# Attention phase: the context maxima moved behind the key maxima, and the next weights' copies moved into unit 2

**Trace summary.** How to read it: one execution, slowest core, us unless ns; L and a number is a source line. 1 busy time by engine, 2 the same in 40 slices (tenths; PEclk the granted TensorE clock), 3 DMA queues, 4 the chain that set the end, 5 groups by cost and what they waited for, 6 DMA issues and landing times. The chain is left out here.

```text
span 1498.3 us, 22308 instructions
## 1 busy us (share of the span) xinstructions
PE 1301.3 (87%) x8410; PEld 800.2 (53%) x8421; DVE 1008.0 (67%) x1794; ACT 784.7 (52%) x1019; POOL 718.5 (48%) x326
## 2 busy tenths in 40 slices
PE   5959999999999999999999999979999667679118
PEld 4735555555555555555555555537666545468018
DVE  6256677676677677677566666674687599466984
ACT  5225555555555555555455555546455545448753
POOL 3406767766766767767766667652100234101000
PEclk9979999999999999999999999999999789999559
DMA  5440000000000000000000000004000100000001
GB/s 209 178 131 1 16 17 1 16 17 1 16 16 1 16 16 1 16 16 1 16 16 1 16 16 1 1 25 165 1 1 1 35 1 2 1 0 0 0 0 57
DMA packets 38171, 39.15 MB, mean 26 GB/s; under 512 B 2606, under 2 KB 34714, under 8 KB 38068
## 3 DMA queue, kind: packets, MB, share of 16 engines
q1 hardware_dynamic: 38068, 37.75, 7.6%
HBM read 26.49 MB, written 11.12 MB: 25 GB/s over the span
## 5 line engine op out<-in xcount | busy, mean ns | idle before, releaser
L625 POOL TENSOR_TENSOR att_acc<-att_acc,att_probs 128x1024 f32<-128x1024 f32 (+1 forms) x224 | 541.1, 2415 | 80.5 <-ACT att_probs L681 46.0
L753 DVE TENSOR_REDUCE att_mx<-att_side 128x1 f32<-128x512 f32 x528 | 339.6, 685 | 57.2 <-PE att_side L871 50.8
L681 ACT ACTIVATE att_probs<-att_sc 128x1024 f32<-128x1024 f32 x256 | 262.2, 1025 | 117.5 <-PE att_sc L927 113.4
L939 PE MATMUL att_po<-att_probs,att_v 128*64 128x512 f32 (+1 forms) x1152 | 268.4, 601 | 0.0
L620 POOL TENSOR_TENSOR att_acc<-att_probs 128x1024 f32<-128x1024 f32 x32 | 76.4, 2388 | 216.8 <-ACT att_probs L681 216.8
L939 PEld LDWEIGHTS att_po<-att_probs,att_v 128*64 128x64 f32 (+1 forms) x1152 | 74.2, 136 | 134.9 <-issue 119.2
L871 PE MATMUL att_side<-att_kh,att_qh 64*128 64x512 f32 x528 | 126.5, 465 | 17.1 <-DVE att_mx L753 12.6
L779 DVE SCALAR_TENSOR_TENSOR res_x<-att_side,att_o_inv,res_x 128x256 f32<-128x256 f32 x264 | 115.6, 479 | 30.9 <-PE att_side L910 20.6
L927 PE MATMUL att_sc<-att_qh,att_kh 64*128 64x512 f32 (+1 forms) x576 | 128.2, 430 | 1.0 <-ACT att_probs L681 1.0
L927 PE MATMUL att_sc<-att_qh,att_kl 64*128 64x512 f32 (+1 forms) x576 | 117.8, 394 | 0.0
L927 PE MATMUL att_sc<-att_ql,att_kh 64*128 64x512 f32 (+1 forms) x576 | 116.6, 390 | 0.0
(11 more groups left out here) (325 smaller groups left out, 2605.9 us busy)
## 6 DMA issues: line engine op xcount, KB each, us to landing
v_scratch<-val_vs SPq DMA_DIRECT2D x16, 512.0 KB
att_v<-v_scratch SPq DMA_DIRECT2D x16, 512.0 KB
moe_raw<-w_upT SPq DMA_DIRECT2D x2, 1408.0 KB, 10.0
res_x<-x SPq DMA_DIRECT2D x4, 512.0 KB, 5.9
moe_raw<-w_downT SPq DMA_DIRECT2D x2, 1024.0 KB, 6.3
out<-res_x SPq DMA_DIRECT2D x4, 512.0 KB, 3.1
att_qm<-att_maxrow SPq DMA_DIRECT2D x66, 2.0 KB
wv_raw<-L_xattn_Wkv SPq DMA_DIRECT2D x1, 1024.0 KB
```

What stands on the lines that cost most here:

```text
L625: nc.gpsimd.tensor_tensor(a[0:rows, :, :], a[0:rows, :, :], slot[0:rows, :, :], ALU.add).then_inc(acc_done, 1)
L681: nc.scalar.activation(dst, src, ACT.Exp).then_inc(exp_done, 1)
L753: nc.vector.tensor_reduce(mx[:, 4 * head + tile, half:half + 1], bank[:, :], AX.X, ALU.max).then_inc(side_done, 1)
L939: last = pe.matmul(po[rows_of[h], :], v[j // 2][0:rows, t, rows_of[h]], pr[0:rows, h, :], start=(t == 0), stop=(t == NKT - 1), skip_group_ ...
```

**Timings so far.**

| what | value |
|---|---|
| time, median of 3 (lowest to highest) | 1502.29 us (1500.07 to 1502.39) |
| the profiled execution: time, span | 1500.07 us, 1498.3 us |
| TensorE matmuls, busy share of the span | 1301.3 us, 87% |
| VectorE, ScalarE, GpSimd | 1008.0, 784.7, 718.5 us |
| attention, 344 to 459 us: TensorE busy, granted clock | 112.13 of 115 us, 1.00 |
| the same stretch: VectorE, ScalarE, GpSimd | 80.49, 63.06, 80.61 us |
| TensorE idle before the matmuls of L871 (max), the whole program | 17.1 us, of it 12.6 for L753 |
| one copy of `weights` (L639), 36 in all, 128 x 256 | 399 to 416 ns |

**Computes.**

```python
def _L0_xattn_ref(x, latents, mask, g1, b1, g2, b2, Wq, Wkv, Wout):
    xn = layer_norm(x, g1, b1)                 # x: the context, 77 rows
    ln_lat = layer_norm(latents, g2, b2)       # 1024 rows
    q = ln_lat @ Wq
    kv = jnp.concatenate([xn, ln_lat], axis=1) @ Wkv
    k, v = jnp.split(kv, 2, axis=-1)
    ...                                        # 16 heads of 64
    weight = jnp.einsum('bhld,bhnd->bhln', q * scale, k * scale)
    weight = jnp.where(full_mask[:, None, None, :], weight, neg)
    weight = jax.nn.softmax(weight, axis=-1)
    out = jnp.einsum('bhln,bhnd->bhld', weight, v)
    return out @ Wout
```

**Modification.** The two cmax jobs move from the beginning of a unit's second part (behind inv) to the beginning of its third part (behind v6, ahead of s8 and the turn). The final reduction over all maxima, which stood behind max 15, now stands behind cmax 1. The copies of the next pair's weights move from behind the projection q at the end of unit 1 to behind the second exponential of unit 2, with a wait for the side jobs of unit 1.

```diff
--- before.py
+++ after.py
@@ -451,8 +451,8 @@
     k = [[("k", i)] if j % 2 == 0 else [] for i in range(3)]
     out = [("out", i) for i in range(4)]
     first = [s[0], *m[0:2], s[1], *m[2:4], s[2], *m[4:6], *k[0], s[3], *m[6:8], ("sum", 0), *v[0:3]]
-    second = [("inv", 0), ("cmax", 0), ("cmax", 1), s[4], *m[8:10], s[5], *m[10:12], *k[1], s[6], *m[12:14], s[7], *m[14:16], *v[3:7]]
-    third = [s[8], ("turn", 0), *out[0:2], *k[2], ("q", (j + 2) % UNITS), *out[2:4], *v[7:9]]
+    second = [("inv", 0), s[4], *m[8:10], s[5], *m[10:12], *k[1], s[6], *m[12:14], s[7], *m[14:16], *v[3:7]]
+    third = [("cmax", 0), ("cmax", 1), s[8], ("turn", 0), *out[0:2], *k[2], ("q", (j + 2) % UNITS), *out[2:4], *v[7:9]]
     return first + second + third
 
 
@@ -701,11 +701,11 @@
                                 act.wait_ge(side_ready, p * JOBS + (PRO + last_out[0] + 1))
                                 act.wait_ge(wop_low, p)
                                 nc.scalar.activation(wop_h[:, :].unsqueeze(1), wo[:, ds(p, 1), :], ACT.Copy).then_inc(wop_done, 1)
+                            if j == 2 and i == 1:
+                                act.wait_ge(side_done, p * JOBS + (PRO + first_job[2]))
+                                weights(p + 1)
                         elif kind in "qk":
                             high(kind, i, p * JOBS + (PRO + n), n % SIDE_BANKS, (j // 2 + 1) % 2)
-                            if kind == "q" and j == 1:
-
-                                weights(p + 1)
                         n += kind in SIDE
 
             outputs_out(PAIRS * UNITS * NKT + PSLOTS, PAIRS * JOBS + (PRO + last_out[-1] + 1 - JOBS))
@@ -738,11 +738,6 @@
                             out=con[:, k, b, :], in0=drop[:, b, :], scalar=f32(lat[:, k, b * S:b * S + 1]),
                             in1=f32(con[:, k, b, :]), op0=ALU.mult, op1=ALU.add).then_inc(ctx_done, 1)
 
-
-            def negated(n):
-                dve.wait_ge(side_done, n + 1)
-                nc.vector.tensor_reduce(negmax[:, :], mx[:, :, :], AX.X, ALU.max, negate=True).then_inc(negmax_done, 1)
-
             def job(kind, i, n, slot, highs, kslot, units):
 
 
@@ -752,14 +747,14 @@
                     head, tile, half = i % 2, i // 4, i // 2 % 2
                     nc.vector.tensor_reduce(mx[:, 4 * head + tile, half:half + 1], bank[:, :], AX.X,
                                             ALU.max).then_inc(side_done, 1)
-                    if i == 15 and units is not None:
-                        negated(n)
                 elif kind == "cmax":
                     nc.vector.tensor_reduce(mx[:, 4 * i:4 * i + 4, 2],
                                             bank[:, 0:4 * CP].rearrange("p (t c) -> p t c", c=CP), AX.X,
                                             ALU.max).then_inc(side_done, 1)
-                    if i == 1 and units is None:
-                        negated(n)
+                    if i == 1:
+                        dve.wait_ge(side_done, n + 1)
+                        nc.vector.tensor_reduce(negmax[:, :], mx[:, :, :], AX.X, ALU.max,
+                                                negate=True).then_inc(negmax_done, 1)
                 elif kind == "turn":
                     if units is not None:
```

**Effect.** Slower: a run takes 1.6% more time than it did.

The changed kernel takes 1525.28 us (median; 1524.76 to 1528.18) against 1502.29 before: a ratio of 1.016, 95% interval 1.0146 to 1.0172, so 23 us slower. The prediction was 1511 us with a range up to 1519.

What follows compares the result with a forecast made beforehand. TensorE, working almost without a break, was taken to bound the attention phase. Terms of -14 and +15 us for cmax and +8 for the copies gave +9 on 1502.3, or 1511 us, 8 times in 10 between 1503 and 1519.

Steps and rivals of the forecast that it cites:

- Step 1: Ahead of the max matmuls: with cmax gone, 0.30 us plus perhaps 0.15 per unit is saved, -14 us over 32 units.
- Step 2: At the turn, which now waits for cmax's reductions and final maximum: a new stall, 0.47 us x 32 = +15 us.
- Step 3: Weight copies: no gain where they leave; in unit 2 k0 waits about 1.0 us for them, 8 times, +8 us.

**Why the prediction was wrong: a gain that was read off the weight loads.**

The direction and the two new waits were right; the failed step is the gain that was set against them.

**Main cause of the measured outcome.** TensorE now waits at the turn, the transpose of the negated maxima, in every unit: the new place has put the score products with the context keys (cmax), VectorE's two reductions of them and the final maximum right ahead of it. These waits are 17.2 us in the trace. With the move of cmax alone the kernel took 1519.15 us against 1500.6; with the same order but VectorE's cmax reductions cut from 0.87 to 0.29 us a pair the wait was gone and it took 1497.98 us against 1501.55. The other 7 us are the first key projection's (k0's) wait for the next pair's weights: with the copies moved alone it took 1508.11 against 1500.6.

**Step 1, the stall cleared in front of the max matmuls: predicted -0.45 us x 32 = -14 us; measured -0.1 us x 32 = -3 us.** This is the miss. In the kernel before, cmax stood ahead of a group of score matmuls (s4) and of the first pair of max matmuls behind them (m8). The prediction took 0.30 us per unit from a row that says that weight loads of the max matmuls waited 9.6 us for the cmax reductions. But the load starts while the matmuls ahead of it still run. The load of m8, before and after the change:
```profile
482.81 0.21 PEld L871 LDWEIGHTS att_side<-att_kh,att_qh 64*128 64x128 f32 x2 [0.30 <-DVE att_mx L758]
```
```profile
490.95 0.19 PEld L866 LDWEIGHTS att_side<-att_kh,att_qh 64*128 64x128 f32 x2
```
All but 0.03 of the 0.30 us passed while s4's last matmuls ran (482.54 to 482.94). From their start to that of m8 it was 0.30 us with cmax in front (482.54 to 482.84) and 0.24 without (490.94 to 491.18), so that stall was worth 0.06 us, and half of it was lost again just ahead: inv to m8, less cmax's own 0.47, went from 1.20 to 1.17. The Trainium skill states the mechanism ("TensorE: Matmul & The Clock Gate", Part 2, Step-by-step: what each phase is for: weight loads are pulled ahead of matmuls in flight, the matmuls keep their order); the trace agrees, 0.30 us listed for the load and 0.06 seen by the matmul.

The other 0.15 us, an earlier start of the reductions that TensorE would profit from, came to 0.08: m8 to the start of the values went from 4.46 to 4.38 us. A pair of max matmuls starts when both of its PSUM banks have been read, and with three banks its second bank is the one of the first matmul of the pair before. So the next pair, m10, waits until m8's first reduction has ended, with cmax in front or without: it starts 1.34 us behind m8 before, 1.26 after. VectorE needs 0.66 us per reduction, 1.33 per pair, and TensorE's steps from m10 to m12 and on to m14 are 1.34 us in both kernels (485.52 to 486.87, 493.78 to 495.12). Once m8 has run, VectorE sets the pace until the values start. With these reductions reading half of their columns the kernel before took 1458.84 us instead of 1500.6. The Trainium skill's "VectorE: DVE Perf Modes" (The TRN2 errata, table) has a read from PSUM cost a fixed part plus, without a perf mode, one cycle of 0.96 GHz per element, from which an estimate of 267 ns less for 256 elements fewer follows; the traces agree, with means of 685 against 419 ns.

**Step 2, the stall made at the turn: predicted +0.47 us x 32 = +15 us; measured 0.57 x 32 = +18 us.** The mechanism was right. The chain from the start of cmax to the turn was taken as 1.8 us and is 1.90: 0.67 until VectorE starts, 0.87 for the two reductions, a gap of 0.04, 0.18 for the final maximum, and 0.14 until the turn runs. TensorE has 1.33 us of work in between.

**Step 3, the copies of the weights: predicted no gain where they leave and +1.0 us x 8 = +8 us where they arrive; measured +0.87 x 8 = +7 us.** The mechanism was right, the size slightly high: with the copies moved alone the stretches of a unit (inv to values, values to turn) were as before, and k0 waits 0.9 us eight times.

**The sum.** -14 + 15 + 8 = +9 should have been -3 + 18 + 7 = +22; 23 were measured. Of the 13 us between the two sums 11 are step 1. The range, which ended at 1519, allowed for no failure of that term as a whole.

**What stays open.** Of the 23.7 us between the two profiled spans, 22.3 lie between the first and the last turn and 1.4 behind it. The part behind the last turn took 506.4 us before and 507.9 after, and up to 509.9 in the traces of the other runs; its cause is not shown. Whether another place of cmax, one that splits no run of values and leaves VectorE time before the turn, would be faster wasn't tried.

**What to carry to other kernels.**

An idle time listed for weight loads isn't by itself time that TensorE's matmuls lose (here 0.30 us was listed and 0.06 lost); measure a stall between the starts of the matmuls on both sides of it. Before a gain is booked for clearing one wait, look for what paces the stretch next: here the values started 3.96 us behind the first of an unbroken run of VectorE reductions, with and without the job ahead of it. A short chain through another engine (two reductions and a final one, 1.9 us from TensorE back to TensorE) needs that much other work of TensorE between its ends, and moving its head costs the shortfall in every iteration.

**What the runs showed that was not expected.**

- An engine busy for 80.49 of 115 us (VectorE, 70%) paced one that was busy for 112.13 (TensorE, 98%): with VectorE's max reductions reading half of their columns TensorE ran 769 matmuls instead of 726 in that time, at 113.61 us busy. The busy share of pipelined matmuls hides short waits between them; the count in a fixed stretch shows them.
- Cutting the run of sixteen value matmuls in two with cmax between made them take 3.73 us instead of 3.58, and cmax 0.57 instead of 0.47: 0.25 us per cut, 8 us over 32 units, with no wait in the trace. Why is not shown.
